# Second-layer bias of an edge network: written into PSUM by ScalarE instead of multiplied in by TensorE

## What was changed

The four bias products of a chunk are gone. ScalarE writes the bias, broadcast over the four tiles, into banks 4 and 5 (`lay_bias`), after it has copied the former contents out and after the second part of `zhi`, ahead of the segments. TensorE waits for that write (`bias_laid`) and adds its three products per tile on top (`start=False` throughout). Ahead of the loop two products open the banks once (`w_opened`). The bias now comes in by one broadcast transfer into `b2t`, is put in order as `b2w`, and `ones`, `b2hl` and what made them are gone. ScalarE's loop body begins at an address that is a multiple of 128 instructions (`addr_align`), the other engines' as before.

```diff
--- before.py
+++ after.py
@@ -82,10 +82,13 @@
         turn(i)
 
 
-def steps(engine, step):
+def steps(engine, step, block=None):
+
 
     for n in range(-1, R0):
         step(Chunk(0, n), None, None, None)
+    if block:
+        engine.addr_align(block)
     with engine.Fori(0, TURNS) as i:
         for k in range(UN):
             m = i * FINDS + k // GC
@@ -152,8 +155,7 @@
         b1c = eb("b1c", [P, 1])
         w2hi = eb("w2hi", [P, KV], f32r)
         w2lo = eb("w2lo", [P, KV], f32r)
-        b2hl = eb("b2hl", [P, KV], f32r)
-        ones = eb("ones", [P, P], f32r)
+        b2w = eb("b2w", [P, KV])
         idx_all = eb("idx_all", [P, 2 * EC], i32)
         ndcol = eb("ndcol", [P, EC])
 
@@ -176,9 +178,6 @@
             ctp = ps("ctp", [P, ST, KV])
             w2 = ps("w2", [P, KV])
             b2t = ps("b2t", [P, KV])
-            b2p = ps("b2p", [P, KV])
-            b2h = ps("b2h", [P, KV], f32r)
-            onesf = ps("onesf", [P, P])
             xq = ps("xq", [D, G, CH])
             qs = ps("qs", [P, G, TC, O])
             dcur = ps("dcur", [P, EC], i32)
@@ -202,7 +201,7 @@
 
             dst_in, weights_in, w2_zero, nodes_made = sem("dst_in"), sem("weights_in"), sem("w2_zero"), sem("nodes_made")
             w_split, neg_made, tables_stored, tiles_in = sem("w_split"), sem("neg_made"), sem("tables_stored"), sem("tiles_in")
-            padded_made, rank_made = sem("padded_made"), sem("rank_made")
+            rank_made = sem("rank_made")
             q_made, q_copied, first_found = sem("q_made"), sem("q_copied"), sem("first_found")
             xq_in = [sem(f"xq_in{i}") for i in range(G)]
             q_out = [sem(f"q_out{i}") for i in range(G)]
@@ -218,14 +217,12 @@
                     sp.dma_start(dT[:, :, :], dnow.rearrange("(b p e) -> p b e", b=BT, p=PT)).then_inc(tiles_in, 16)
                     sp.dma_start(tp[:, :], dbefore.rearrange("(b p e) -> p b e", b=BT, p=PT)[:, :, 0],
                                  allow_slow_non_contiguous=True).then_inc(tiles_in, 16)
-                    sp.wait_ge(w2_zero, 3)
+                    sp.wait_ge(w2_zero, 2)
                     sp.dma_start(w2[0:D, 0:O], Wk2).then_inc(weights_in, 16)
                     sp.dma_start(w2[D:P, O:KV], Wv2).then_inc(weights_in, 16)
                     sp.dma_start(w1[0:D, 0, :], W1).then_inc(weights_in, 16)
                     sp.dma_start(w1[D:P, 1, :], W1).then_inc(weights_in, 16)
-                    b2_row = b2.rearrange("(a o) k -> a (o k)", a=1)
-                    sp.dma_start(b2t[0:1, :], b2_row).then_inc(weights_in, 16)
-                    sp.dma_start(b2t[32:33, :], b2_row).then_inc(weights_in, 16)
+                    sp.dma_start(b2t[:, :], b2.rearrange("o k -> (o k)").partition_broadcast(P)).then_inc(weights_in, 16)
                     sp.dma_start(ctp[:, :, :], Ctp).then_inc(weights_in, 16)
                     consts = ((b1c[:, :], b1), (wout[:, :, :], Wout), (wself[:, :], Wself), (gb[:, :], gamma_beta),
                               (m0e[:, :], M0e), (m0x[:, :], M0x), (m1[:, :], M1), (m2[:, :], M2), (mb[:, :], mbias),
@@ -306,7 +303,6 @@
                 def _(dve):
                     v = nc.vector
                     v.memset(w2[:, :], 0.0).then_inc(w2_zero, 1)
-                    v.memset(b2t[:, :], 0.0).then_inc(w2_zero, 1)
                     v.memset(w1[:, :, :], 0.0).then_inc(w2_zero, 1)
                     v.memset(steps_up[:, :, 0:1], 0.0).then_inc(rank_made, 1)
                     v.memset(goes_on[:, :, 1:], 1.0).then_inc(rank_made, 1)
@@ -315,13 +311,7 @@
                     dve.wait_ge(wq_in, 16)
                     v.tensor_copy(wqp[:, :].rearrange("p (h d) -> p h d", h=H),
                                   wq[:, :].rearrange("p (d h) -> p h d", h=H)).then_inc(wq_made, 1)
-                    v.memset(onesf[:, :], 0.0).then_inc(padded_made, 1)
                     v.memset(epsc[:, :], EPS)
-                    dve.wait_ge(padded_made, 1)
-                    v.memset(onesf[0:1, :], 1.0).then_inc(padded_made, 1)
-                    v.memset(onesf[32:33, :], 1.0).then_inc(padded_made, 1)
-                    dve.wait_ge(padded_made, 3)
-                    v.tensor_copy(ones[:, :], onesf[:, :])
 
                     dve.wait_ge(nodes_made, 2)
                     v.tensor_scalar(nodeh[:, :], nodei[:, :], 0.5, None, ALU.add)
@@ -331,10 +321,10 @@
                     dve.wait_ge(neg_made, 1)
                     v.tensor_scalar(neg[:, :], same[:, :], 1.0, BIG, ALU.subtract, ALU.mult).then_inc(neg_made, 1)
 
-                    dve.wait_ge(weights_in, 16 * 7)
-                    v.tensor_copy(b2p[:, 0:O].rearrange("p (h d) -> p h d", h=H),
-                                  b2t[:, :].rearrange("p (d h k) -> p k h d", h=H, k=2)[:, 0, :, :]).then_inc(padded_made, 1)
-                    v.tensor_copy(b2p[:, O:KV], b2t[:, :].rearrange("p (o k) -> p k o", k=2)[:, 1, :]).then_inc(padded_made, 1)
+                    dve.wait_ge(weights_in, 16 * 6)
+                    v.tensor_copy(b2w[:, 0:O].rearrange("p (h d) -> p h d", h=H),
+                                  b2t[:, :].rearrange("p (d h k) -> p k h d", h=H, k=2)[:, 0, :, :])
+                    v.tensor_copy(b2w[:, O:KV], b2t[:, :].rearrange("p (o k) -> p k o", k=2)[:, 1, :])
                     by_head = lambda a: a.rearrange("p j (h d) -> p j h d", h=H)
                     to_head = lambda a: a.rearrange("p j (d h) -> p j h d", h=H)
                     v.tensor_copy(by_head(chi[:, :, 0:O]), to_head(ctp[:, :, 0:O])).then_inc(w_split, 1)
@@ -342,15 +332,11 @@
                     w2v, w2hv, w2lv = (a[:, :].unsqueeze(1) for a in (w2, w2hi, w2lo))
                     v.tensor_copy(by_head(w2hv[:, :, 0:O]), to_head(w2v[:, :, 0:O])).then_inc(w_split, 1)
                     v.tensor_copy(w2hv[:, :, O:KV], w2v[:, :, O:KV]).then_inc(w_split, 1)
-                    dve.wait_ge(padded_made, 5)
-                    v.tensor_copy(b2h[:, :], b2p[:, :]).then_inc(w_split, 1)
-                    v.tensor_copy(b2hl[:, :], b2p[:, :]).then_inc(w_split, 1)
-                    dve.wait_ge(w_split, 6)
+                    dve.wait_ge(w_split, 4)
                     v.tensor_tensor(by_head(clo[:, :, 0:O]), to_head(ctp[:, :, 0:O]), by_head(chi[:, :, 0:O].bitcast(fp32)), ALU.subtract)
                     v.tensor_tensor(clo[:, :, O:KV], ctp[:, :, O:KV], chi[:, :, O:KV].bitcast(fp32), ALU.subtract)
                     v.tensor_tensor(by_head(w2lv[:, :, 0:O]), to_head(w2v[:, :, 0:O]), by_head(w2hv[:, :, 0:O].bitcast(fp32)), ALU.subtract)
                     v.tensor_tensor(w2lv[:, :, O:KV], w2v[:, :, O:KV], w2hv[:, :, O:KV].bitcast(fp32), ALU.subtract)
-                    v.tensor_tensor(b2hl[32:33, :], b2p[32:33, :], b2h[32:33, :].bitcast(fp32), ALU.subtract)
 
                     dve.wait_ge(tiles_in, 32)
                     v.tensor_tensor(feq[:, :, :], dT[:, :, :], dT[:, :, 0:1].broadcast_to([PT, BT, P]),
@@ -428,6 +414,7 @@
             z_done, zhi_done, zlo_done = sem("z_done"), sem("zhi_done"), sem("zlo_done")
             hid_done, hidhi_done, hidlo_done, ww_done, wkq_done = (
                 sem("hid_done"), sem("hidhi_done"), sem("hidlo_done"), sem("ww_done"), sem("wkq_done"))
+            w_opened, bias_laid = sem("w_opened"), sem("bias_laid")
             kq_done, vv_done, attn_done = sem("kq_done"), sem("vv_done"), sem("attn_done")
             et_full, et_done = sem("et_full"), sem("et_done")
             at_full, mf_done, mr_done, mt_full, mg_done, below_done = (
@@ -573,6 +560,10 @@
                         act.wait_ge(below_done, b.turn(GC) + 1)
                         k = b.r % GC * TC
                         f(rv[:, s, :, O + D:], below[:, b.r // GC % 2, k:k + TC, :], ACT.Exp).then_inc(p_done, 1)
+
+                    def lay_bias():
+
+                        f(wb, b2w[:, :].unsqueeze(1).broadcast_to([P, TC, KV]), ACT.Copy).then_inc(bias_laid, 1)
 
                     def edge_weights(t):
                         s = t.slot(2)
@@ -656,6 +647,9 @@
                             z_first_part(c, 0)
                             hidden_first_part(c)
                             z_first_part(c, 1)
+                        if t.there() and c.there():
+                            act.wait_ge(ww_done, t.value() + 1)
+                            lay_bias()
                         if b.there():
                             segments(b)
                         if c.there() and c.r % 2 == 1:
@@ -676,7 +670,9 @@
                             f(rslot[:, :], rowc[:, at], ACT.Copy, bias=SR / 2, scale=0.5).then_inc(row_slot, 1)
 
                     act.wait_ge(lastd_in, 16)
-                    steps(act, step)
+                    act.wait_ge(w_opened, 1)
+                    lay_bias()
+                    steps(act, step, block=P)
 
                 @block.vector
                 def _(dve):
@@ -843,14 +839,13 @@
 
                     def edge_weights(c):
                         pe.wait_ge(hidlo_done, c.value() + 1)
```

(14 more changed lines are left out.)

## The computation

```python
def tensor_product(x_e, sh, w, C):
    acc = sh[:, 0:1] * (x_e @ C[:, 0, :])
    for s in range(1, S):
        acc = acc + sh[:, s:s + 1] * (x_e @ C[:, s, :])
    return acc * w

def mlp2(x, w1, b1, w2, b2):
    return jax.nn.relu(x @ w1 + b1) @ w2 + b2
...
    q = (tfn_features @ Wq).reshape(n, H, DQK)
    x_dst = tfn_features[edge_dst]
    wk = mlp2(edge_features, k_w1, k_b1, k_w2, k_b2)
    wv = mlp2(edge_features, v_w1, v_b1, v_w2, v_b2)
    k = tensor_product(x_dst, edge_sh, wk, Cqk).reshape(-1, H, DQK)
    v = tensor_product(x_dst, edge_sh, wv, Cv).reshape(-1, H, DV)
    attn = jnp.einsum('ehd,ehd->eh', q[edge_src], k)
    amax = jax.ops.segment_max(attn, edge_src, num_segments=n)
    ex = jnp.exp(attn - amax[edge_src])
    denom = jax.ops.segment_sum(ex, edge_src, num_segments=n)
    alpha = ex / (denom[edge_src] + 1e-16)
    upd = jax.ops.segment_sum(v * alpha[..., None], edge_src, num_segments=n)
    upd = upd.reshape(n, OV) @ W_out
    out = tfn_features @ W_self + upd
    mu = out.mean(axis=0)
    var = out.var(axis=0)
    return (out - mu) * jax.lax.rsqrt(var + EPS_BN) * gamma + beta
...
    x = _layernorm(x + _L0_gnn_ref(x, edge_attr_64, edge_attr_9, ...), axis=-1)
    x = _layernorm(x + _L1_gnn_ref(x, edge_index, edge_attr_64, ...), axis=-1)
```

## Baseline

| what | value |
|---|---|
| time, median of 3 (lowest to highest) | 4930.99 us (4928.78 to 4931.81) |
| span of the profiled execution | 4933.6 us |
| PE busy | 4682.7 us (95%), 35555 instructions |
| PEld busy | 4427.9 us (90%) |
| DVE busy | 4055.8 us (82%) |
| ACT busy | 3264.3 us (66%), 6486 instructions |
| POOL busy | 3620.1 us (73%) |
| DMA | 1003.24 MB, mean 203 GB/s |

### One profiled run, no edit

The page is one execution under the profiler, slowest core; times in us unless marked ns, Lnnn a source line. Parts: engine busy times, 40 slices in busy tenths (PEclk is TensorE's granted clock), DMA queues, the critical chain, the costliest instruction groups (busy, mean ns, idle before and its releaser), DMA issues. The chain is left out here.

```text
span 4933.6 us, 115249 instructions
## 1 busy us (share of the span) xinstructions
PE 4682.7 (95%) x35555; PEld 4427.9 (90%) x35555; DVE 4055.8 (82%) x5047; ACT 3264.3 (66%) x6486; POOL 3620.1 (73%) x3494
## 2 busy tenths in 40 slices
PE   7999999999999999999999999999999999998256
PEld 6999999999999999999999999999999999998144
DVE  5888888888888888888888888888888888886335
ACT  2576666677666667776666677666667766666136
POOL 3777777777777777777777777777777777775370
PEclk9999999999999999999999999999999999999578
DMA  8899999999999999999999999999999999997230
GB/s 218 195 217 218 215 215 219 216 216 216 218 216 216 217 217 216 216 218 216 215 218 216 217 215 219 215 216 217 216 217 217 218 215 214 219 217 158 93 79 27
DMA packets 679344, 1003.24 MB, mean 203 GB/s; under 512 B 105939, under 2 KB 364053, under 8 KB 679045
## 3 DMA queue, kind: packets, MB, share of 16 engines
q1 hardware_dynamic: 560740, 750.71, 68.3%
q0 software_dynamic: 112960, 242.16, 21.2%
q10 hardware_dynamic: 5600, 9.83, 0.7%
HBM read 823.43 MB, written 178.93 MB: 203 GB/s over the span
## 5 line engine op out<-in xcount | busy, mean ns | idle before, releaser
L838 PE MATMUL psum<-chi,zhi 128*128 128x256 f32 x7840 | 2190.7, 286 | 0.0
L545 POOL DMA_INDIRECT gq<-qtab,idxs x1568 | 1836.5, 1171 | 477.8 <-issue 477.5
L841 PE MATMUL psum<-clo,zhi 128*128 128x256 f32 x7840 | 2114.7, 279 | 0.0
L540 POOL DMA_INDIRECT gx<-in_xg,idxs x1568 | 1490.9, 951 | 464.7 <-issue 448.0
L840 PE MATMUL psum<-chi,zlo 128*128 128x256 f32 x6272 | 1747.6, 279 | 0.0
L696 DVE TENSOR_TENSOR z<-psum,shb 128x1536 f32<-128x1536 f32 (+1 forms) x784 | 1132.7, 1486 | 424.9 <-PE psum L810 424.9
L838 PEld LDWEIGHTS psum<-chi,zhi 128*128 128x128 f32 x7840 | 1472.7, 188 | 1.9 <-issue 1.9
L841 PEld LDWEIGHTS psum<-clo,zhi 128*128 128x128 f32 x7840 | 1471.8, 188 | 0.0
L840 PEld LDWEIGHTS psum<-chi,zlo 128*128 128x128 f32 x6272 | 1178.3, 188 | 2.0 <-issue 2.0
L619 ACT ACTIVATE ot<-psum 128x400 f32<-128x400 f32 x784 | 400.1, 510 | 940.5 <-PE psum L868 939.2
L590 ACT ACTIVATE zhi<-z 128x1536 fp32r<-128x1536 f32 (+1 forms) x784 | 1008.2, 1286 | 1.9 <-DVE z L696 1.9
(11 more groups left out here) (220 smaller groups left out, 6051.4 us busy)
## 6 DMA issues: line engine op xcount, KB each, us to landing
shb<-in_shT SPq DMA_DIRECT2D x392, 640.0 KB
shb<-in_shT SPq DMA_DIRECT2D x392, 512.0 KB
rows<-ot SPq DMA_DIRECT2D x392, 416.0 KB
e<-in_eT SPq DMA_DIRECT2D x392, 128.0 KB
drow<-rankd SPq DMA_DIRECT2D x392, 128.0 KB
gx<-in_xg,idxs POOLq DMA_INDIRECT x1568
gq<-qtab,idxs POOLq DMA_INDIRECT x1568
qtab<-qs ACTq DMA_DIRECT2D x25, 256.0 KB, 5.4
```

Of the source, the lines that this page charges most:

```text
L540: nc.gpsimd.indirect_dma_start(out=gx[:, s, k, :], out_offset=None, in_=xg[:, :], in_offset=bass.IndirectOffsetOnAxis(ap=ids[:, k:k + 1], ...
L545: nc.gpsimd.indirect_dma_start(out=gq[:, s, k, :], out_offset=None, in_=qtab[:, :], in_offset=bass.IndirectOffsetOnAxis(ap=ids[:, TC + k:T ...
L838: mm(tpb[:, k, :], zhi[:, s, j, e], chi[:, j, :], start=(j == 0), stop=False)
L841: last = mm(tpb[:, k, :], zhi[:, s, j, e], clo[:, j, :], start=False, stop=(j == ST - 1))
```

## Timing with the edit

The edit hardly moved the run time (-0.29%).

| | before | changed |
|---|---|---|
| time, median | 4931.84 us | 4918.40 us |
| lowest to highest of 6 runs | 4928.78 to 4935.28 us | 4910.51 to 4924.99 us |
| PE busy | 4682.7 us (95%) | 4578.0 us (93%) |
| ACT busy | 3264.3 us (66%) | 3639.6 us (74%) |
| POOL busy | 3620.1 us (73%) | 3609.5 us (73%) |

The ratio is 0.9971, with a 95% interval of 0.9961 to 0.9981: faster by 13 us, or 0.3%, where 151 us were forecast. TensorE's busy time fell by 105 us and its products by 1566, so the work did go; it came back as waiting, and as slower products behind each wait.

The account below looks back on a forecast made before the run. TensorE, without idle time in the steady main loop, was taken as the bound: 4931 - 185 (bias products removed) + 34 (waits for scores) = 4780 us, the forecast rounding down slightly; range 4748 to 4865 us, faster 0.87.

Parts of the forecast that it names:

- The size of what is taken out: TensorE's second layer: four bias products of 0.12 us leave each chunk, 0.47 us, over 392 chunks 185 us gained.
- The term for the attention scores: Every fourth chunk, TensorE's turning of the scores must wait about 0.35 us for them, 98 times, 34 us given back.
- a doubt at the edge of the range: GpSimd's gathers or the transfers might not go at the shorter pace; TensorE then waits for rows, 4800 to 4931 us.
- The write of the bias: ScalarE's extra 128x1024 write, 1.02 us, fits its idle time, comes some 2 us before TensorE needs it, off the path.
- one that might delay a copy by 0.1 us a chunk: Slower case: DMA or GpSimd sets the pace, ScalarE's extra instruction and moved loop delay TensorE's copy; about 4970 us; slower 0.06.

## Afterwards

### Why the forecast was wrong

**The size of what is taken out was nearly right.** The forecast read 0.12 us a product, 0.47 us a chunk and 185 us in all. With GpSimd relieved of one gather a chunk in both kernels, the kernel before took 4920.4 us and the changed one 4766.4 us: 154 us. Three starts in one chunk each (the tensor products, the second layer, what follows it), first of the kernel before, then of the changed one with the gather left out, show where the 31 us went:

```profile
2510.13 0.42 PE L838 MATMUL psum<-chi,zhi 128*128 128x256 f32 x1
...
2516.62 0.28 PE L850 MATMUL psum<-b2hl,ones 128*128 128x256 f32 x1
...
2518.52 0.27 PE L896 MATMUL psum<-idn,mr 128*128 128x128 f32 x1
```

```profile
2507.70 0.42 PE L834 MATMUL psum<-chi,zhi 128*128 128x256 f32 x1
...
2514.44 0.28 PE L846 MATMUL psum<-w2hi,hidhi 128*128 128x256 f32 x1
...
2515.87 0.27 PE L891 MATMUL psum<-idn,mr 128*128 128x128 f32 x1
```

The second layer went from 1.90 to 1.43 us, by 0.46 us in the mean of four chunks, 181 us in 392. But the 56 products of the tensor product take 6.74 us here where they took 6.49. In the kernel before one chunk in four had 6.49 us and the others 6.74; with the shorter step all have 6.74 in the stretch that was read. That gives back 0.25 us in every fourth chunk, about 25 us. What makes the one chunk quicker wasn't tried.

**The term for the attention scores was wrong.** The forecast let TensorE wait 0.35 us in every fourth chunk for the scores, 34 us in all, since their reduction ends just ahead of the transpose (its own starts, 0.47 us earlier less 0.15 us of room, give 0.32). There is no such wait: the transpose is of the four chunks up to the one before, whose last scores were made a whole step earlier (the code waits for `g.value() + GC`, not for one more). In the changed kernel the transpose begins while the reduction of the newest scores is still running:

```profile
2504.43 0.68 DVE L745 TENSOR_REDUCE attn<-kq 128x32 f32<-128x512 f32 x1
...
2504.89 0.27 PE L887 MATMUL psum<-idn,attn 128*128 128x128 f32 x1
```

It does so in 97 of 98 cases, and TensorE has no idle time ahead of any of them. Two instructions that stand next to each other in a timeline needn't be bound to each other; the semaphore's count says which result is waited for. With this term gone and the other at 154 us, the forecast's sum would have been 4777 us; the 4780 came near that only because two errors of opposite sign, 31 and 34 us, nearly cancelled.

**The step that failed: TensorE was taken for the only bound.** The forecast saw GpSimd "391 us busy in 500" with nothing but issue gaps, and read it as an engine that never waits for a buffer, a doubt at the edge of the range. The same row, added up, was the answer: 390.88 us busy and 375 instructions with a gap of 0.30 us, 112 us, make 503 us, the whole stretch of 500 (a few of the gaps are shorter). GpSimd had no free time. It needed 11.3 us a chunk, as much as TensorE's 11.35, and a chunk of 10.95 us was open to TensorE alone. So the main cause of the outcome is GpSimd's issue of the gathers, which keeps the pace near 11.3 us a chunk: the changed kernel did 309 chunks between 500 and 4000 us, the kernel before 308, and the changed kernel with one of the eight gathers left out 320. Leaving the same gather out of the kernel before changed nothing in its loop, 308 chunks again, so there TensorE was the bound and GpSimd just kept up. Cutting 864 KB of a chunk's other transfers, with all gathers kept, took the DMA share from 0.98 to 0.53 and left the time at 4924 us, so it isn't the transfers.

**How it loses the time.** GpSimd falls behind TensorE a little with every chunk, unseen, until rows come too late. What shows it is the lead: the time from the end of the last of a chunk's four gathers of node rows to TensorE's transposes of these rows. Two chunks of the changed kernel, then one of the kernel before:

```profile
2492.53 0.94 POOL L527 DMA_INDIRECT gx<-in_xg,idxs  x1 [0.30 <-issue]
...
2505.68 0.60 PE L806 MATMUL psum<-idn,gx 128*128 128x128 f32 x4
...
2684.15 0.94 POOL L527 DMA_INDIRECT gx<-in_xg,idxs  x1 [0.30 <-issue]
...
2691.52 0.60 PE L806 MATMUL psum<-idn,gx 128*128 128x128 f32 x4
```

```profile
2476.33 0.94 POOL L540 DMA_INDIRECT gx<-in_xg,idxs  x1 [0.30 <-issue]
...
2485.48 0.60 PE L810 MATMUL psum<-idn,gx 128*128 128x128 f32 x4
```

In the changed kernel the lead shrinks from 12.2 to 6.4 us over 17 chunks, and then TensorE waits 3.88 us, until 2706.68 us. In the kernel before it is 8.2 to 9.7 us in every chunk from the 20th to the 388th, where the same kernel with one gather less has some 22 us, because GpSimd then runs ahead until the buffers are full. So a lead of under one chunk was in the trace of the kernel before, and it says that GpSimd had nothing in hand. That it doesn't drift there, though neither engine waits for the other, may come from the way VectorE's operations end the gathers (below); no run shows it.

TensorE waited 18 times between 1000 and 3800 us. Behind the wait at 2706.68 us the granted clock was 0.50 from 2706 to 2712 us, and that cost about 2.6 us more. Against the run with one gather less 11 chunks are missing between 500 and 4000 us, 120 us of the 152 us between the two kernels; 21 waits in that stretch, 75 us, and the slower products behind them, 39 us, make 114 of these 120. The lower clock isn't a loss of its own, though: with 864 KB a chunk less to transfer the waits were shorter, the granted clock stayed at 1.00, and the time was the same, since GpSimd's pace was. What the transfers do set is how long a gather takes to land. In that run TensorE could use the rows 1.8 us after the last gather's end, where with all transfers it waited until 8.9 us after it.

**Why a gather costs more than its own length.** The shortest lasts 0.94 us, and with the gap eight need 9.9 us. The rest is mostly VectorE's doing. Rows of VectorE and of GpSimd in the changed kernel:

```profile
2511.19 2.35 DVE L717 TENSOR_TENSOR zlo<-z,zhi 128x1536 fp32r<-128x1536 f32 x2
2513.57 0.69 DVE L726 TENSOR_TENSOR zhi<-z,zhi 64x512 fp32r<-64x512 f32 x1
...
2521.62 2.39 DVE L717 TENSOR_TENSOR zlo<-z,zhi 128x1536 fp32r<-128x1536 f32 x2
```

```profile
2511.79 1.96 POOL L527 DMA_INDIRECT gx<-in_xg,idxs  x1 [0.30 <-issue]
...
2522.87 1.36 POOL L527 DMA_INDIRECT gx<-in_xg,idxs  x1 [0.30 <-issue]
```

The subtractions end at 2513.54 and 2524.01 us, the gathers at 2513.75 and 2524.23, 0.21 and 0.22 us later. Read over the trace of the changed kernel from 300 to 4400 us, some 420 of 2896 gathers lasted over 1.15 us, and nine in ten of them ended 0.20 to 0.23 us after an operation of VectorE that reads two operands from SBUF; before the change 632 of 2890, all of them with offsets of 0.21 to 0.23 us. Which operation runs matters: of the gathers that began while VectorE had over 0.9 us left of an operation, all 165 at these subtractions were held, and none of 407 at the products of z (`z<-psum,shb`), which read one of their two operands from PSUM. What gathers last beyond 0.94 us sums to about 0.9 us a chunk on both sides. Shortening two of VectorE's subtractions from 512 to 8 columns, with all gathers kept, took that to 0.2 us and gave 4765.9 us, as good as leaving a gather out. The Trainium skill, "SBUF — State Buffer", section "SBUF: two separate sides", states that VectorE and GpSimd share a pair of ports that is locked for a whole instruction, by VectorE also when it has two inputs in SBUF and GpSimd's operation reads SBUF. By that page the held gathers are expected, and which operations hold them here, 165 of 165 against 0 of 407, agrees with it. The page measured about 115 ns from VectorE's end to the end of the wait; here it is 0.20 to 0.23 us, and the measurement decides.

**ScalarE was rightly read, but for one part of the change.** The write of the bias took 1.03 us where 1.02 was forecast. It ends 2.2 us on the mean, and never less than 1.4 us, before the product that needs it (forecast: some 2 us), and no wait of TensorE is for it. The alignment wasn't priced at all: ScalarE's loop appeared only as one that might delay a copy by 0.1 us a chunk, with 4970 us. With the alignment, the trace shows no cost. Taking it away alone gave 5121.0 us, 203 us more than the changed kernel, and 331 us more where the gather was left out too (5096.9 against 4766.4 us). ScalarE's loop then fetches instructions anew in every turn, 4.9 fetches of about 8 KB, and stands still 6.6 us. Part of this stop is hidden where GpSimd is the bound: with it TensorE no longer waits for rows inside the loop. The kernel before has no alignment either and fetches nothing inside its loop, so it is the place together with the write that was added; which of place and length decides wasn't tried. The Trainium skill, "Runtime: NRT & Kernel Launch", section "Instruction fetch mechanics", states that an engine holds only two blocks of instructions and that a branch to one that isn't held stops it until it is fetched; the stop once in a turn agrees. The page gives 16 KiB for a block. The packets on this queue are of about 8 KB, so for what one fetch brings here the measurement decides.

### What to carry to other kernels

Take each engine's busy time in a steady stretch and add the fixed gap that it has before each instruction, here 0.30 us for GpSimd's gathers. An engine whose sum is the stretch has no slack, even when nobody waits for it; what is taken out of the bounding engine is then worth only what that second engine leaves, here 13 us of 154. The lead of an engine that works ahead says the same: if it is far shorter than the buffers allow, the engine has nothing in hand. After adding instructions to a loop look at the instruction queues: here a loop that was longer by a write a step was fetched anew every turn in one place and not in another.

### What the runs showed of the hardware

- A gather that GpSimd issues while VectorE works on two operands in SBUF is held until 0.20 to 0.23 us after the end of that operation, and then lasts for example 1.96 us instead of 0.94 (all 165 that began with over 0.9 us of a subtraction to go). Behind an operation with one operand in PSUM none of 407 was.
- After 3.9 us without work TensorE's granted clock was 0.50, 1.2 GHz in place of 2.4, and its next four transposes took 1.11 us instead of 0.60, so the two chunks at this wait took 6.5 us longer. In the run with fewer bytes of harmonics, waits of up to 2.1 us between 2000 and 2500 us left the granted clock at 1.00.
- With a DMA share of 0.98, rows that TensorE waited for came 8.9 us after the end of the last gather; at 0.53 rows were used without a wait 1.8 us after it.
- The changed kernel's loop of ScalarE, without the alignment to a multiple of 128 instructions, was fetched again in each of 47 turns, 4.9 packets of about 8 KB a turn, at 4.3 to 7.0 us a turn in the time; aligned, the instruction queue carried nothing between 304 and 4485 us.
- ScalarE writes 128x1024 into PSUM from SBUF in 1.03 us, as fast as it reads them out (1.02 us).
